# Silus of the last two groups in two earlier sessions, and the first norm's addition moved from VectorE to ScalarE

## The edit

The silus and gates of group 2 are done at the end of pair 0 and those of group 3 at the end of pair 1; before, both stood in pair 2. Their tiles are turned one pair later, in pairs 1 and 2, in banks 6 and 7 for all groups, and `z_half` and `store_bc` move with them. `add_ln` is done by ScalarE as one activation a tile (scale `s1`, bias `nm1`, whose sign GpSimd now turns in a further operation), and `add_ln(0)` stands ahead of the first `chunk_decay`. The diff, cut:

```diff
         def turned(g, j):
-            if g < G - 1:
-                return bank[6 + j % 2][:, 0:DI + N]
-            return bank[5 - j % 2][:, 0:DI + N]
+            return bank[6 + j % 2][:, 0:DI + N]
...
 # SyncE, pair
+                    if isinstance(i, int) and 1 <= i <= 2 and k == 0:
+                        ahead(2 * i, 0, sums=False)
+                        store_bc(1 + i)
+                        ahead(2 * i, 0, chunk=False)
...
 # GpSimd, add_factors
-                pool.tensor_tensor(nm1[:, t], r1[:, 0, t], mv1[:, t, 0], ALU.mult).then_inc(s1_ready, 1)
+                pool.tensor_tensor(rm1[:, t], r1[:, 0, t], mv1[:, t, 0], ALU.mult).then_inc(s1_ready, 1)
+                pool.wait_ge(halves, 3)
+                pool.wait_ge(s1_ready, 3 * g + 2)
+                pool.tensor_tensor(nm1[:, t], rm1[:, t], minus_g[:, :], ALU.mult).then_inc(s1_ready, 1)
...
 # ScalarE
+            def add_ln(g):
+
+                act.wait_ge(s1_ready, 3 * g + 3)
+                act.wait_ge(xn_ready, g + 1)
+                for t in range(g * GT, (g + 1) * GT):
+                    last = act.activation(x_all[:, t, :], x_all[:, t, :], ACT.Identity, bias=nm1[:, t:t + 1], scale=s1[:, t:t + 1])
+                last.then_inc(xx_ready, 1)
...
             act.wait_ge(cv_ready, 2 * NB)
+            add_ln(0)
             chunk_decay(0, 0, 0)
...
 # ScalarE, pair
-                if isinstance(i, int) and i == 2:
-
-                    for m in range(NB):
-                        silu_block(2, m)
-                    gate_half(2, 0)
-                    gate_half(2, 1)
                 if begun(i):
                     take_ygT(2 * i - 1, 1)
                     sum_squares(2 * i - 1, 1)
                 if isinstance(i, int) and i == 2:
-                    gate_half(G - 1, 0)
-                    gate_half(G - 1, 1)
                     for j in range(GT):
-                        take_xs(2, j)
+                        take_xs(G - 1, j)
...
                 scale_off(2 * i + 1, 1)
...
-                if isinstance(i, int) and i == 2:
-                    for m in range(NB):
-                        silu_block(G - 1, m)
+                if isinstance(i, int) and i == 1:
+                    for j in range(GT):
+                        take_xs(2, j)
...
                 if not last:
                     chunk_decay(2 * i + 3, 1, i + 1)
+                if isinstance(i, int) and i < 2:
+
+                    for m in range(NB):
+                        silu_block(2 + i, m)
+                    gate_half(2 + i, 0)
+                    gate_half(2 + i, 1)
+                if isinstance(i, int) and i == 1:
+                    add_ln(1)
                 if isinstance(i, int) and i == 2:
-                    take_xs(G - 1, 3)
+                    add_ln(2)
+                    add_ln(3)
                 if begun(i):
                     ln2(i - 1)
...
 # TensorE, pair
                 diag(2 * i, 0)
...
-                if isinstance(i, int) and i == 1:
-                    z_half(2, 0)
-                    z_half(2, 1)
-                    z_half(G - 1, 0)
+                if isinstance(i, int) and 1 <= i <= 2:
+
+                    pe.wait_ge(cv_ready, (i + 2) * NB)
+                    pe.wait_ge(z_read, 2 * (i + 2))
+                    for j in range(GT):
+                        turn_tile(i + 1, j)
                 if isinstance(i, int) and i == 2:
-                    z_half(G - 1, 1)
...
+                    pe.wait_ge(xs_ready, NT)
...
                 diag(2 * i + 1, 1)
...
+                if isinstance(i, int) and i < 2:
+                    z_half(2 + i, 0)
+                    z_half(2 + i, 1)
                 project(2 * i, 0)
...
 # VectorE: its add_ln and the calls of it are gone; the waits between the pairs
             pair(0)
-            dve.wait_ge(xx_ready, 2)
             dve.wait_ge(z_read, 2 * 2)
             pair(1)
-            dve.wait_ge(xx_ready, 3)
-            add_ln(3)
+            dve.wait_ge(xx_ready, 2)
             pair(2)
             dve.wait_ge(xx_ready, G)
             dve.wait_ge(z_read, 2 * G)
```

More of the change, by code:

```diff
@@ L132, in build @@
         nm1 = sb("nm1", [P, NT])
+        rm1 = sb("rm1", [P, NT])
+        minus_g = sb("minus_g", [P, GT])
         rows = sb("rows", [P, ST, ROW])
@@ L365, in pair @@
                 for k in range(2):
-                    ahead(2 * i + k, k, chunk=not last, sums=not (last or late and k == 1))
+                    if isinstance(i, int) and 1 <= i <= 2 and k == 0:
+                        ahead(2 * i, 0, sums=False)
+                        store_bc(1 + i)
+                        ahead(2 * i, 0, chunk=False)
+                    else:
+                        ahead(2 * i + k, k, chunk=not last, sums=not (last or late and k == 1))
                     if k == 0 and begun(i - 2):
@@ L377, in _ @@
             pair(1)
-            store_bc(2)
             pair(2)
-            store_bc(G - 1)
             sp_q.wait_ge(bc_stored, 16 * G)
@@ L436, in _ @@
             pool.memset(pair_step[:, :], 2 * P).then_inc(consts, 1)
+            pool.memset(minus_g[:, :], -1.0).then_inc(halves, 1)
             pool.iota(first_slot[:, :], pattern=[[0, 2], [CAP, E]], base=0, channel_multiplier=0,
@@ L789, in pair @@
                 take_ygT(2 * i, 0)
-                if isinstance(i, int) and i == 2:
-                    take_xs(G - 1, 0)
                 if begun(i - 1):
@@ L794, in pair @@
                     hidden(i - 2, 3)
-                if isinstance(i, int) and i == 2:
-                    take_xs(G - 1, 1)
-                    take_xs(G - 1, 2)
                 if not last:
@@ L908, in z_half @@
                     else:
-                        pe.wait_ge(xs_ready, 2 * GT)
+                        pe.wait_ge(xs_ready, 3 * GT)
                 for j in range(2):
@@ L967, in _ @@
             pe.wait_ge(ffn_in, 48)
-            pe.wait_ge(halves, 2)
+            pe.wait_ge(halves, 3)
             y_bank = (bank[0], bank[2])
@@ L1094, in pair @@
                     turn_tile(1, 3)
-                if isinstance(i, int) and i == 1:
-                    z_half(2, 0)
-                    z_half(2, 1)
-                    z_half(G - 1, 0)
-                if isinstance(i, int) and i == 2:
-                    z_half(G - 1, 1)
[L1102 to L1112, removed]
+                if isinstance(i, int) and 1 <= i <= 2:
[3 more added lines that the diff above has]
+                        turn_tile(i + 1, j)
+                if isinstance(i, int) and i == 2:
+                    pe.wait_ge(xs_ready, NT)
                 if begun(i - 1):
@@ L1125, in pair @@
                 diag(2 * i + 1, 1)
[L1126 to L1129, removed]
                 if begun(i - 1):
@@ L1140, in pair @@
                     rank(i - 2)
-                    if isinstance(i, int) and i == 2:
-                        pe.wait_ge(xs_ready, NT - 1)
                     overflow(i - 2)
[L1144 to L1147, removed]
             for i in range(3):
@@ L1269, in normalise @@
                 last.then_inc(xn_ready, 1)
[L1271 to L1276, removed]
             def tap(g, m, k):
@@ L1323, in _ @@
             after_step(dve.tensor_scalar(nA[:, 1, :], nA[:, 0, :], -1.0, None, ALU.mult))
-            add_ln(0)
             dve.wait_ge(sp_exp, 1)
@@ L1501, in pair @@
                 carry_state(2 * i + 1)
-                if isinstance(i, int) and i == 0:
-                    add_ln(1)
                 summed(2 * i, 0)
@@ L1531, in pair @@
                         tap(G - 1, 1, k)
-                if isinstance(i, int) and i == 1:
-                    add_ln(2)
                 residual(2 * i, 0)
```

## The computation

```python
x = x + attn(layernorm(x))     # L0_attn
x = x + ffn(layernorm(x))      # L0_ffn: 8 experts of 160 slots, and an overflow layer

# attn(x): x itself is added once more
xn = (x - mu) * rsqrt(var + LN_EPS) * ln_w + ln_b
z, xBC, dt = split(xn @ in_proj_w.T)
xBC = silu(causal_conv1d(xBC, conv_w, 4 taps) + conv_b)
xs, Bm, Cm = split(xBC)
dt = softplus(dt + dt_bias); A = -exp(A_log)
y = ssd(xs * dt, dt * A, Bm, Cm) + D_skip * xs      # a scan over chunks
yg = y * silu(z)
yg = yg * rsqrt(mean(yg ** 2) + RMS_EPS) * norm_w
return x + yg @ out_proj_w.T
```

## Where the time went without the edit

| what | value |
|---|---|
| runs | 201.64, 200.98, 199.0 us; median 200.98 us |
| the profiled execution's own time | 196.36 us |
| its span in the profile | 194.5 us |
| granted TensorE clock, mean | 0.921 |
| PE busy | 154.8 us (80%) |
| DVE busy | 136.4 us (70%) |
| ACT busy | 119.6 us (61%) |
| POOL busy | 111.5 us (57%) |

### Its profile

The page is one execution under the profiler, slowest core; times in us unless marked ns, Lnnn a source line. Parts: engine busy times, 40 slices in busy tenths (PEclk is TensorE's granted clock), DMA queues, the critical chain, the costliest instruction groups (busy, mean ns, idle before and its releaser), DMA issues.

```text
span 194.5 us, 3750 instructions
## 1 busy us (share of the span) xinstructions
PE 154.8 (80%) x907; PEld 124.6 (64%) x907; DVE 136.4 (70%) x470; ACT 119.6 (61%) x340; POOL 111.5 (57%) x197
## 2 busy tenths in 40 slices
PE   0299998666778748998998998989989596999920
PEld 0158455244567635877897896969786486999810
DVE  2799999899999980465899898989886324444400
ACT  3156799989845396996868676886764321433400
POOL 2489500094555803065887979899777550057883
PEclk9999699999799687699999999999999759999975
DMA  5900401552624013033655533460311006113343
GB/s 116 322 3 2 121 15 64 118 150 85 182 76 151 16 54 94 0 92 135 142 185 128 146 127 95 147 180 23 97 57 32 5 13 161 30 19 29 31 38 27
DMA packets 19615, 17.05 MB, mean 88 GB/s; under 512 B 4061, under 2 KB 14443, under 8 KB 19600
## 3 DMA queue, kind: packets, MB, share of 16 engines
q1 hardware_dynamic: 17648, 15.56, 27.9%
q0 software_dynamic: 1952, 1.32, 4.9%
HBM read 12.24 MB, written 4.50 MB: 86 GB/s over the span
## 4 chain that ended last, share of the span: by engine, by line
POOL 21%; PE 19%; DVE 18%; issue 17%; ACT 16%; DMA 4%; POOLq 2%; DVEq 0%; SPq 0%; ACTq 0%
PE bank L1194 4%; POOL slots_dram L526 4%; ACT cv L617 4%; PE bank L1208 3%; DVE acc L1287 3%; POOL rs L506 2%; DVE state L1390 2%; POOL out_rows L577 2%; DMA rows<-slots_dram 2%; POOL xw L478 2%; PE bank L881 2%; DVE m_t L1399 2%; DVE hT_last L1287 2%; DVE st L1252 2%; POOL msq L490 2%
## 5 line engine op out<-in xcount | busy, mean ns | idle before, releaser
L478 POOL TENSOR_TENSOR xw<-xs_all,w_all 128x256 f32<-128x256 f32 (+1 forms) x16 | 12.1, 759 | 16.6 <-DVE w_all L1370 16.5
L675 ACT ACTIVATE late<-csb,ncs_all 128x128 f32<-128x128 f32 x64 | 20.5, 405 | 1.2 <-DMA csb<-cs_dram 1.2
L577 POOL DMA_INDIRECT out_rows<-raw,tok x10 | 15.6, 1556 | 9.7 <-ACT raw L847 6.9
L734 ACT ACTIVATE late<-bank,par 128x256 f32<-128x256 f32 x28 | 12.6, 473 | 12.6 <-PE bank L1044 12.6
L490 POOL TENSOR_TENSOR msq<-ssq,eps_sum 128x1 f32<-128x1 f32 x16 | 5.5, 345 | 25.5 <-ACT junk L695 25.5
L994 PE MATMUL bank<-xdt,m_t 128*128 128x64 f32 x128 | 16.9, 276 | 2.1 <-issue 1.8
L994 PEld LDWEIGHTS bank<-xdt,m_t 128*128 128x128 f32 x128 | 16.2, 198 | 3.5 <-issue 3.5
L526 POOL DMA_INDIRECT slots_dram<-rowS,sloti x14 | 14.5, 1034 | 6.0 <-issue 6.0
L893 PE MATMUL bank<-xnT,win 128*128 128x512 f32 x24 | 15.0, 750 | 3.4 <-ACT sz_all L606 2.4
L1044 PE MATMUL bank<-xfT,wo 128*128 128x256 f32 x56 | 16.4, 417 | 0.1
L1075 PE MATMUL bank<-wo,late 128*128 128x128 f32 x112 | 15.3, 291 | 0.0
(11 more groups left out here) (174 smaller groups left out, 432.7 us busy)
## 6 DMA issues: line engine op xcount, KB each, us to landing
csb<-cs_dram SPq DMA_DIRECT2D x16, 256.0 KB, 3.6
w1s<-in_w SPq DMA_DIRECT2D x8, 256.0 KB, 3.4
w2s<-in_w SPq DMA_DIRECT2D x8, 256.0 KB, 4.0
x_all<-in_x SPq DMA_DIRECT2D x4, 256.0 KB, 5.0
bc_dram<-cv SPq DMA_DIRECT2D x4, 256.0 KB, 3.4
bcT<-bc_dram SPq DMA_DIRECT2D x16, 64.0 KB, 2.6
out_rows<-outrow SPq DMA_DIRECT2D x7, 128.0 KB
slots_dram<-fill SPq DMA_DIRECT2D x1, 645.0 KB, 5.4
```

What stands on the lines that cost most here:

```text
L478: pool.tensor_tensor(by_head(xw[:, k, :], HD), by_head(xs_of(c), HD), heads(w_all[:, bass.ds(c * H, H)], HD), ALU.mult).then_inc(xw_ready, 1)
L577: pool.indirect_dma_start(out, bass.IndirectOffsetOnAxis(ap=tok[:, t:t + 1], axis=0), yrow[:, t, :], None, bounds_check=T - 1, oob_is_err= ...
L675: last = act.activation(decay[:, k, h * P:(h + 1) * P], csb[:, k, h * P:(h + 1) * P], ACT.Exp, bias=ncs_all[:, bass.ds(c * H + h, 1)])
```

## A guess before measuring

ScalarE's chain of table load, silus, gates and turned tiles was taken to hold TensorE and so VectorE between 40 and 91 us. First pairs 1 to 2 us earlier, third pair about 4 us shorter, 3.4 longer: predicted 199.0 us, range 195.8 to 202.0.

## On the chip

New time over old: 1.0199, so slower.

The changed kernel is slower: the ratio of its time to that of the kernel before is 1.0199, with a 95% interval of 1.0144 to 1.0254. The median is 201.06 us of 12 runs (199.58 to 203.32), against 198.78 us of 12 runs (196.03 to 202.22). The ratio compares undisturbed executions only, and is for that reason larger than that of the two medians, 1.011.

The account below looks back on a forecast made before the run.

Parts of the forecast that it names:

- a fourth pair that begins about 2 us earlier: Start of the fourth pair: expected 1 to 3 us earlier, some 2 us, with the loop after it keeping this.
- The first two pairs: First two pairs: end 1 to 2 us earlier, as VectorE loses four norm additions of about 1.1 us.
- the one ahead of the fourth pair: End of the third pair: VectorE waits for ScalarE's norm additions of the last two groups, 3.4 us.
- An addition was priced at 1.7 us a group: Norm additions on ScalarE: 1.7 us a group, by twice the 0.88 us of two like activations.
- The first session: End of the first pair: about 4.4 us, mostly in ScalarE's 3.00 us gap, costing ScalarE some 1.4 us there.
- The third pair: Third pair, waiting on ScalarE: about 4 us shorter without silus and gates, longer by additions of 3.4 us.
- The strongest way to the other side: ScalarE's additions and loads, 2.56 + 5.1 us, not hidden; TensorE waits in two pairs: 203 us; slower by over 2% 0.08.
- the table loads: ScalarE in the pairs: one more pair of table loads, 2.56 us, at 1.28 us for each load.

## Afterwards

### Why the prediction was wrong

The forecast was 199.0 us, some 1% below the 200.98 us that stood as the time before, by a fourth pair that begins about 2 us earlier. Measured were 201.06 us, with a ratio of 1.0199 (1.0144 to 1.0254) to the kernel before. The range, 195.8 to 202.0 us, held the time, but the direction was wrong. That the time fell into it is in part luck: the forecast counted down from 200.98 us, a median of three runs, and over twelve runs the kernel before took 198.78 us.

The main cause of the loss is the addition of the first norm to x on ScalarE. With that addition put back on VectorE, and the two sessions (a table load, three silus and two gates each) and all their table loads kept, the kernel took 194.9 us, a ratio of 0.9827 (0.9714 to 0.9939): the other half of the change is a gain of 1.7%, and the norm's move spends it and 2% more. From the weights of the scan, made just ahead of the pairs, to the fifth pair that kernel took 61.89 us and the changed one 66.34 us, at the same granted clock of 0.86. With the norm's move alone, and the silus in one session as in the kernel before, the ratio was 1.0189 (1.0055 to 1.0323).

Point by point:

- The first two pairs were to end 1 to 2 us earlier, since VectorE loses additions of 1.1 us each that stand on the path. This is the step that failed: it took the additions off VectorE's path and put the same additions of groups 0 and 1 on ScalarE at nothing. From the weights to the start of the third pair took 34.48 us after and 30.82 us before, 3.66 us more; with the norm back on VectorE it took 31.71 us. The first addition was put on ScalarE between the weights' exponential and the first decays, and VectorE waited 1.37 us for it before its next taps; the second came behind the second session, and VectorE waited 3.98 us for it at the start of the third pair. The first wait stood in the kernel before already and had cost nothing there, the second is set ahead of the third pair by the diff; the forecast counted only the one ahead of the fourth pair, for the last two groups (2.18 us measured).
- An addition was priced at 1.7 us a group on ScalarE. That was right: 1.63, 1.64 and 3.19 us for four groups. But the sum used this price for the last two groups alone, though the forecast itself had filled ScalarE's gaps in the first two pairs with the sessions. All four additions stand in the chain of waits after, and ScalarE's gaps of 3.00 and 3.09 us ahead of `ygT` and `rowC` are gone.
- The first session was to fall mostly into a gap of ScalarE. That was right: the first pair took 11.42 us against 11.81 us, and with the norm on VectorE just the 11.81 us of before.
- The third pair was to lose about 4 us of silus and gates and to gain 3.4 us of additions. It took 19.42 us against 21.63 us, 2.21 us less. With the norm on VectorE it took 17.44 us, 4.19 us less, so the 4 us were sized well; the additions took back 1.98 us of them, less than the 3.4 us.
- The strongest way to the other side was given as additions and loads that are not hidden at all, 203 us. The additions were indeed not hidden. What the loads cost stays open: with two of them left out by Relu in place of Silu for one group, the times fell by about 2.5% against the changed kernel (ratio 0.995, 0.9831 to 1.007, to the kernel before), while the trace shows 0.35 us up to the fifth pair.

That ScalarE's time costs by itself, without anyone waiting for its result, was shown by the opposite run. The kernel with the norm on VectorE was given 16 activations of the same shape, in the same places, into a tile that nobody reads: the ratio went from 0.9827 to 1.0077 (1.002 to 1.0133), and the third pair from 17.44 to 20.04 us. To the fifth pair that is 2.91 of the 4.45 us that the norm's move cost in the traces, so an estimate of about two thirds, from one trace of each kernel; the rest goes there with VectorE's waits for the rows. And when VectorE's three waits were moved to the residual that needs the rows, the ratio stayed at 1.0152 (1.0053 to 1.0251): in the third pair VectorE then waited 6.91 us for a projection whose tiles stood in ScalarE's queue, about as long as the 3.98 and 3.07 us of the two waits that the changed kernel had there.

The trace before made the move look natural. Between 50 and 70 us VectorE was busy 19.64 of 20 us, and ScalarE 11.51 us. The Trainium skill, "Perfetto Trace Analysis", section "Optimizing Scalar/DVE Operations", says that if DVE is saturated, offloading some work to Scalar may make sense. Here it did not pay: the norm's move alone gave a ratio of 1.0189, and with the sessions in as well ScalarE was busy 18.91 of those 20 us, and VectorE 19.62 us.

For the table loads the rows carried the forecast, 1.28 us each. The Trainium skill, "ScalarE: Activation LUTs", section "What ACT_TABLE_LOAD costs", gives 1283 ns for the load and 1380 ns for a drain, 2.66 us for a switch. The trace after agrees on the load and shows no drain: the decays end at 56.63 us, the load starts at 56.64 us, and the first silu at 57.94 us.

Not settled is where all of the 2% lies. From the weights to the fifth pair the two traces differ by 1.49 us, 0.7% of the time; a trace is one execution, and the 2.73 us that after lost ahead of the weights came with a lower granted clock there (0.89 against 0.96), in code that the change leaves alone on TensorE.

### What to carry to other kernels

A gap on an engine can be spent once: all that is moved into it must be added up before any of it is called free, and each half of such a change is worth a run of its own (here 0.9827 for the sessions and 1.0189 for the norm, against 1.0199 together). Work that goes from a busy engine to one that is less busy on average turns its result into a cross-engine wait, so look for the first instruction behind the wait and for what the other engine still has in its queue at that moment. Moving the wait to a later place helps little where the queue itself is what ends last.

### What was unexpected of the hardware

- Work on ScalarE that no instruction reads or waits for cost 2.5% of the kernel, about 5 us by the ratios (0.9827, 0.9714 to 0.9939, and 1.0077, 1.002 to 1.0133), for 6.46 us of activations; without that work ScalarE was busy 64% of the span.
- In the same code at the start, TensorE was granted 1.00 and 0.83 of its clock between 10 and 20 and between 20 and 30 us in one execution, and 0.94 and 0.72 in another, so it fell earlier from its higher level of 2.4 GHz. It had been busy nearly without a gap in both (9.85 and 10.00 of 10 us). In the second execution the weights came at 41.30 and not at 38.57 us, a difference larger than the 1.49 us from there to the fifth pair. How much of it is the clock's was not separated: 0.71 us stood already when TensorE began its 32 products of 128x4 with `xnT`, at 16.53 and not 15.82 us, where both still had 1.00.
